# Attention on stacked queries and keys in place, with unrolled steps

### Which function is being tuned?

```python
def xattn(query, ctx):                       # query = layernorm(x)
    q = (query @ Wq + bq).reshape(B, S, H, Dk).transpose(0, 2, 1, 3)
    k = (ctx @ Wk + bk).reshape(B, S, H, Dk).transpose(0, 2, 1, 3)
    v = (ctx @ Wv + bv).reshape(B, S, H, Dk).transpose(0, 2, 1, 3)
    scores = einsum('bhqd,bhkd->bhqk', q, k) / sqrt(Dk)
    out = einsum('bhqk,bhkd->bhqd', softmax(scores), v)
    return out.transpose(0, 2, 1, 3).reshape(B, S, D) @ Wo + bo

def ffn(x):                                  # x = layernorm(x)
    rn = layernorm(x) * ln_gamma + ln_beta
    probs = softmax(rn @ gate_w.T)
    rw, sel = top_k(probs, 2)
    comb = sum(one_hot(sel, E) * rw[..., None], axis=1)
    h = gelu(einsum('nc,efc->enf', x, w1))
    return einsum('enc,ne->nc', einsum('enf,ecf->enc', h, w2), comb)

x = x + xattn(layernorm(x), ctx)
x = x + ffn(layernorm(x))
```

### What was edited?

The staging buffers, their copies and their semaphores are gone. TensorE reads each batch's slice of `q_res` and `k_res` itself and waits for the stacks' transfers before the scores of batch 0 and of batch 4. The row transfer writes its batch's slice of `q_res`. The steps of TensorE, VectorE, ScalarE and SyncE are unrolled, and so is GpSimd's loop beside them. The expert weights' broadcast, which reuses the memory of `k_res`, waits for the last transposed scores.

```diff
-                for c in range(2):
-                    step(0, c, c)
-                with eng.Fori(1, B // 2 - 1) as t:
-                    for c in range(2):
-                        step(t, c, 2 + c)
-                for c in range(2):
-                    step(B // 2 - 1, c, B - 2 + c)
+                for b in range(B):
+                    step(b // 2, b % 2, b)
...
                 sp.wait_ge(nmT_sb, both(t, c) + 1)
-                sp.dma_start(q_st[u][6:P:32, :, :], nm_T[u][:, :]).then_inc(row_in[u], 16)
+                sp.dma_start(q_res[6:P:32, :, both(t, c), :], nm_T[u][:, :]).then_inc(row_in[u], 16)
...
+                    if n == 0:
+                        sp.wait_ge(t_done, 2 * B)
...
-            with pool.Fori(0, B // 4) as t:
+            for t in range(0, B // 4):
...
-            def stack_copy(t, c, h):
-
-                after(dve, t_done, 2 * (both(t, c) - 2) + h + 1)
-                a = slice(4 * h, 4 * h + 4)
-                nc.vector.tensor_copy(k_st[c % 2][:, a, :], k_res[:, a, both(t, c), :]).then_inc(kst_done, 1)
-                nc.vector.tensor_copy(q_st[c % 2][:, a, :], q_res[:, a, both(t, c), :]).then_inc(qst_done, 1)
...
-            dve.wait_ge(stack_k[0], 16 * (SEGS - 1))
-            dve.wait_ge(stack_kp[0], 16)
-            dve.wait_ge(stack_q[0], 16 * (SEGS - 2))
-            dve.wait_ge(stack_qp, 16 * 2)
-            stack_copy(0, 0, 0)
-            stack_copy(0, 0, 1)
...
-            stack_copy(0, 1, 0)
-            stack_copy(0, 1, 1)
...
-                    stack_copy(t, c + 2, 0)
...
-                    stack_copy(t, c + 2, 1)
...
-                pe.wait_ge(kst_done, 2 * b + h + 1)
-                pe.wait_ge(qst_done, 2 * b + h + 1)
+                if h == 0 and b == 0:
+                    pe.wait_ge(stack_k[0], 16 * (SEGS - 1))
+                    pe.wait_ge(stack_kp[0], 16)
+                    pe.wait_ge(stack_q[0], 16 * (SEGS - 2))
+                    pe.wait_ge(stack_qp, 16 * 2)
+                if h == 0 and b == HALF:
+                    pe.wait_ge(stack_k[1], 16 * (SEGS - len(POOL_K1)))
+                    pe.wait_ge(stack_kp[1], 16 * len(POOL_K1))
+                    pe.wait_ge(stack_q[1], 16 * SEGS)
...
-                        last = nc.tensor.matmul(banks[:, j, i, :], q_st[u][rows64(j), 4 * h + i, :],
-                                                k_st[u][rows64(j), 4 * h + i, :], start=True, stop=True)
+                        last = nc.tensor.matmul(banks[:, j, i, :], q_res[rows64(j), 4 * h + i, b, :],
+                                                k_res[rows64(j), 4 * h + i, b, :], start=True, stop=True)
...
-                        last = nc.tensor.matmul(ps_t[:, j, i, :], k_st[u][rows64(j), 4 * h + i, :],
-                                                q_st[u][rows64(j), 4 * h + i, :], start=True, stop=True)
+                        last = nc.tensor.matmul(ps_t[:, j, i, :], k_res[rows64(j), 4 * h + i, b, :],
+                                                q_res[rows64(j), 4 * h + i, b, :], start=True, stop=True)
```

More of the change, by code:

```diff
@@ L90, in build @@
         v_res = sb("v_res", [P, B, VCOLS])
-        k_st = [sb(f"k_st{u}", [P, G, S], BF16) for u in range(2)]
-        q_st = [sb(f"q_st{u}", [P, G, S], BF16) for u in range(2)]
         mx = [sb(f"mx{u}", [P, 2, G]) for u in range(2)]
@@ L156, in build @@
         vproj_done, v_done = sem("vproj_done"), sem("v_done")
-        kst_done, qst_done = sem("kst_done"), sem("qst_done")
         row_in = [sem(f"row_in{u}") for u in range(2)]
@@ L904, in scores @@
                 b = both(t, c)
-                u = c % 2
-                pe.wait_ge(kst_done, 2 * b + h + 1)
-                pe.wait_ge(qst_done, 2 * b + h + 1)
+                if h == 0 and b == 0:
[7 more added lines that the diff above has]
+                    pe.wait_ge(stack_q[1], 16 * SEGS)
                 if banks is ps_s:
```

### Where does the old version spend its time?

The page is one execution under the profiler, slowest core; times in us unless marked ns, Lnnn a source line. Parts: engine busy times, 40 slices in busy tenths (PEclk is TensorE's granted clock), DMA queues, the critical chain, the costliest instruction groups (busy, mean ns, idle before and its releaser), DMA issues.

```text
span 144.6 us, 2707 instructions
## 1 busy us (share of the span) xinstructions
PE 116.6 (81%) x828; PEld 91.0 (63%) x828; DVE 108.8 (75%) x228; ACT 70.3 (49%) x107; POOL 79.1 (55%) x116
## 2 busy tenths in 40 slices
PE   0449423733999999999999989999898899999790
PEld 0117312222988888887889878776585588888480
DVE  4595899999858786787844774679599992995812
ACT  4033330206153544445465466999976568659100
POOL 6646799997000616345273741973565593994800
PEclk9999995555799999999999999999999999999999
DMA  4799998023400000000000000444400004444202
GB/s 124 211 349 232 224 294 190 0 68 79 118 2 0 7 0 5 5 2 2 0 5 0 2 5 16 146 143 142 138 0 0 0 9 145 145 145 145 73 0 75
DMA packets 9466, 11.73 MB, mean 81 GB/s; under 512 B 1040, under 2 KB 8016, under 8 KB 9456
## 3 DMA queue, kind: packets, MB, share of 16 engines
q1 hardware_dynamic: 9216, 10.95, 26.3%
q0 software_dynamic: 240, 0.66, 1.9%
HBM read 7.84 MB, written 0.56 MB: 58 GB/s over the span
## 4 chain that ended last, share of the span: by engine, by line
PE 57%; DVE 27%; ACT 7%; issue 4%; DMA 2%; POOL 1%; DVEq 0%; ACTq 0%
PE ps L950 22%; PE ps L1046 10%; PE ps L1033 10%; DVE xn L580 4%; DVE mx L637 3%; DVE h_lo L820 3%; DVE k_st L611 3%; PE ps L1054 2%; PE ps L926 2%; DMA x_all<-in_x 2%; ACT rest L538 2%; PE ps L913 2%; DVE q_st L612 2%; ACT h_hi L544 1%; PE ps L869 1%
## 5 line engine op out<-in xcount | busy, mean ns | idle before, releaser
L950 PE MATMUL ps<-v_res,prob 128*128 128x128 f32 (+1 forms) x256 | 36.9, 290 | 0.0
L426 POOL TENSOR_TENSOR y_T<-y_w,y_T 128x512 f32<-128x512 f32 x14 | 27.6, 1970 | 14.8 <-DVE y_w L829 14.0
L950 PEld LDWEIGHTS ps<-v_res,prob 128*128 128x128 f32 x256 | 31.9, 197 | 2.2 <-issue 0.2
L820 DVE TENSOR_TENSOR h_lo<-rest,h_hi 128x1024 fp32r<-128x1024 f32 x16 | 22.3, 1391 | 4.7 <-ACT h_hi L544 4.6
L469 ACT ACTIVATE prob<-ps 128x1024 f32<-128x1024 f32 x16 | 16.4, 1023 | 18.7 <-PE ps L926 18.5
L308 POOL TENSOR_TENSOR rs<-mv,consts 128x1 f32<-128x1 f32 (+2 forms) x13 | 2.6, 201 | 35.2 <-DVE mv L680 33.1
L538 ACT ACTIVATE rest<-ps 128x1024 f32<-128x1024 f32 x16 | 16.4, 1022 | 8.2 <-PE ps L1033 6.0
L637 DVE TENSOR_REDUCE mx<-ps 128x8 f32<-128x1024 f32 x16 | 19.4, 1216 | 0.6 <-PE ps L913 0.6
L544 ACT ACTIVATE h_hi<-rest 128x1024 fp32r<-128x1024 f32 x16 | 17.0, 1060 | 0.6
L1046 PE MATMUL ps<-h_hi,w_hi 128*128 128x512 f32 x32 | 13.2, 413 | 2.3 <-issue 2.3
L829 DVE TENSOR_TENSOR y_w<-ps,k_res 128x512 f32<-128x512 f32 x16 | 11.0, 685 | 4.3 <-DMA k_res<-comb_T_dram 2.6
(11 more groups left out here) (110 smaller groups left out, 197.5 us busy)
## 6 DMA issues: line engine op xcount, KB each, us to landing
k_res<-comb_T_dram SPq DMA_DIRECT2D x8, 512.0 KB, 3.7
q_res<-q_part SPq DMA_DIRECT2D x10, 128.0 KB, 2.7
k_res<-k_part SPq DMA_DIRECT2D x9, 128.0 KB, 4.3
w_raw<-in_w1T SPq DMA_DIRECT2D x1, 1024.0 KB, 9.9
w_raw<-in_w2T SPq DMA_DIRECT2D x1, 1024.0 KB, 7.6
x_all<-in_x SPq DMA_DIRECT2D x2, 256.0 KB, 4.4
ctx_T<-in_ctxT SPq DMA_DIRECT2D x2, 256.0 KB, 4.9
out<-x_all SPq DMA_DIRECT2D x4, 128.0 KB, 1.9
```

What stands on the lines that cost most here:

```text
L426: nc.gpsimd.tensor_tensor(y_T[:, ch, :], y_w[u][:, :], y_T[:, ch, :], ALU.add).then_inc(yT_done, 1)
L820: nc.vector.tensor_tensor(h_lo[v][:, :, :], h_sb[u][:, :, :], h_hi[v][:, :, :], ALU.subtract)\
L950: last = nc.tensor.matmul(ps_o[h][:, VW * i:VW * i + WIN], prob[h][:, head % 2, head // 2 % 4, :], v_res[:, both(t, c), VW * head:VW * hea ...
```

### How long did it take before?

| what | value |
|---|---|
| median of the timed runs | 147.48 us (146.45 to 147.74) |
| span of the profiled execution | 144.6 us (its own device time is not listed apart from the three runs) |
| TensorE matmul busy | 116.6 us (81%) |
| VectorE busy | 108.8 us (75%) |
| GpSimd busy | 79.1 us (55%) |
| ScalarE busy | 70.3 us (49%) |
| chain that ended last | PE 57%, DVE 27%, ACT 7%, issue 4% |

### What did the forecast say?

VectorE's staging copies were taken to bound the stretch before the first attention step, TensorE the steps themselves. Removing 5.99 us of copies, less 0.5 us exposed, gains about 5.5 us: 141.9 us, range 140.0 to 143.8 us.

### Faster or slower?

The edit saved 3.4% of the run time.

The changed kernel took 142.62 us (median; 141.1 to 145.1) against 147.30 us before (146.45 to 147.74). The ratio is 0.966, with a 95% interval of 0.960 to 0.972; it leaves out the run of 145.1 us, in which the chip was in the slower of two states. The profiled execution took 142.85 us and spans 140.6 us, 4.0 us less than the span before.

What follows compares the result with a forecast made beforehand.

Steps and rivals of the forecast that it cites:

- What the copies cost ahead of the first step: Before the first attention step, VectorE's staging copies of batch 0 (3.91 us) and batch 1 (2.08 us) vanish: 5.99 us gained.
- 0.3 us of matmuls exposed: Before the first step, the first maxima now wait for TensorE's scores, whose matmuls give back 0.3 us.
- 0.2 us for work that comes closer together: Before the first step, score groups and row transfer of batch 0 come closer together, giving back 0.2 us.
- Copies in the steps cost nothing: Inside the attention steps TensorE sets the pace, so removing VectorE's staging copies there gains nothing.
- The clock: TensorE's clock, 0.75 granted in 34.5 to 42 us: full clock earlier (up to 1.5 us more), or slow part moves too.
- The rest moves as a block: Weight splits, gate and expert layer start from the end of attention and should shift together.

### Why was the prediction right, and where its steps missed?

The forecast was 141.9 us, from a gain of about 5.5 us; measured were 142.62 us and a ratio of 0.966. The direction, the range and the main cause held. The main cause is the row of staging copies on VectorE ahead of the first attention step: with these eight copies, for batches 0 and 1, alone put back, the kernel took 147.27 us, as against 147.30 us before the change and 142.62 us after it. Unrolling is not the cause: with every copy put back and the loops still gone it took 147.79 us. Below, the turn is the matmul that transposes batch 1's negated maxima ahead of the first attention step; a normalization starts with the reciprocal of `rden`, once the products of its batch are done.

- **What the copies cost ahead of the first step: held.** The forecast took 5.99 us from the chain of waits, and all of it did lie on the path. It is a price of the place more than of the operation: copies of one shape took 0.28 us at best and 2.59 us at worst. The 2.59 us one began at 20.55 us, while a GpSimd addition ran from 19.74 to 22.10 us and a fill of `y_T` from 22.02 to 22.99 us, and ended at 23.14. In the two unrolled kernels with this copy it began at 20.50 and 20.45 us, took 2.70 us, and ended 0.16 and 0.15 us behind the fill, against 0.15 us here. The Trainium skill ("SBUF — State Buffer", section "SBUF: two separate sides") says that VectorE in its two-port modes and GpSimd take one port pair in turn, each for a whole instruction. That the copy was held up behind GpSimd agrees with that, but it ended behind the second of the two operations, which began 1.5 us after it; no run here moved GpSimd's work, so the reason is not shown.

- **"0.3 us of matmuls exposed": mis-sized.** The first maxima started 2.81 us earlier, not 3.91: 1.10 us were given back. The forecast held that the transfers into the stacks had landed by 20.5 us, and they had: the last query transfer took 4.5 us from its issue at about 15.8 us. But a landing at about 20.4 us, a further 0.25 us to the first score matmul and 0.63 us of scores already put the first maxima 0.7 us behind the 20.55 us at which the copies began. The other 0.4 us came from the transfer itself, which landed at 20.75 us in the changed kernel, where TensorE stood for 1.40 us after its transposes. Why it landed later is open: the same transfer took 3.8 to 5.8 us in seven kernels with the loads of the expert weights at their old place or only the second one moved. With both loads issued behind it, it took 3.7 us, the scores followed the transposes after 0.18 us, the maxima started 0.86 us earlier, and the kernel took 140.74 us; one trace at the edge of that spread does not show that the loads were the cause. Moving the second load alone left the transfer at 4.76 us.

- **"0.2 us for work that comes closer together": mis-sized.** From the first maxima to the turn the kernel before took 10.10 us, with 2.08 us of copies, and the kernel after 8.71 us. So 0.69 us came back. VectorE's remaining operations got longer: the third part of the keys 1.14 us instead of 0.80, the two small multiplications 0.78 instead of 0.43. GpSimd splits weights beside both, in both kernels; that this is the reason is not shown.

- **"Copies in the steps cost nothing": wrong.** The share of busy time suggested this: TensorE was busy 25.48 of 26.00 us. But it was so in the kernel after too (25.51 of 26.00), with more matmuls done. In unrolled kernels the stretch from the first to the seventh normalization took 38.79 us with copies, both with all of them and with those of batches 2 to 7 alone, and 37.63 or 37.64 us in the five without. That is 1.16 us. In one step, 0.56 us of it, a copy of 0.82 us delays the maxima, and the next scores need their banks; for the rest no such wait shows. With the copies of batches 2 to 7 alone put back, the kernel took 144.62 us. Against the looped kernel the change gained 0.66 us there, since the loop with copies took 38.29 us; unrolling with the copies kept made that stretch 0.50 us longer.

- **The clock: left open, and it went the unfavourable way.** TensorE's clock was at its lower level of 1.2 GHz from about 21.1 to 38.2 us before the change and from about 19.6 to 36.7 us after it; ahead of the fall TensorE had idled for 2.50 us before its transposes in the one and for 1.53 us in the other. The rise to 2.4 GHz came 1.5 us earlier and the turn 4.2 us earlier, so 6.3 us behind the turn were at the lower level instead of 3.6. The first step took 8.73 us from the turn to its normalization against 7.79. Kernels whose turn stood where it was before differ in the same way: with every copy put back and the loops gone 4.3 us were at the lower level and this cut took 8.06 us, with the first eight copies alone put back 5.6 us and 8.46 us. So the cut goes roughly with the time at the lower level, and that the change is what delayed the rise is not shown. With matmuls that nobody reads keeping TensorE busy, the clock stayed at 2.4 GHz, this cut took 7.10 us and the kernel 141.55 us. The Trainium skill ("TensorE: Matmul & The Clock Gate", Part 1) says that the point where the clock rises differs from run to run of one kernel; the rises at 38.2, 38.9 and 40.2 us in the three kernels with a turn at 34.6 us are in line with it, though none of them was profiled twice.

- **"The rest moves as a block": held.** From the seventh normalization to the end it was 63.96 us before and 63.88 us after.

So the sum came near in part by luck, because errors offset each other. Ahead of the first step 1.79 us were given back where 0.5 us were allowed, and 0.94 us more went between the turn and the first normalization; against that stand 0.66 us gained in the steps and 0.08 us behind them. The span shows 4.0 us of gain, 1.5 us less than forecast; the medians of the timed runs differ by 4.7 us. The 0.7 us between them may lie in which executions were profiled: runs of the kernel before whose spans were 144.5 to 144.9 us took 146.48 to 146.68 us, so its profiled span of 144.6 us belongs to one of its quicker runs, while the changed kernel was profiled in a run of 142.85 us, a little above its median.

### What carries over to other kernels?

Work that an engine does on data another engine could read in place costs what it delays, so look for it in the stage where its engine ends the waits; in this kernel eight copies ahead of the pipelined steps were worth 4.65 us, and the twenty-four in the steps 1.2 us. A stage where TensorE is 98% busy can still be lengthened by VectorE: compare the period of the steps and the count of matmuls, not only the busy share. One trace is one draw: the last query transfer took 3.8 to 5.8 us with the same transfers queued ahead of it, and the clock rose 3.6, 4.3 and 5.6 us behind a turn at the same place. When copies are taken away, the next releaser is what they hid; here it was a transfer that had landed at about 20.4 us, only 0.2 us ahead of the first copy, and the work behind it.

### What did the runs show of the hardware?

- The same 128x512 bf16 copy on VectorE took 0.28 us at best and 2.59 to 2.70 us where it began beside a long GpSimd operation; it then ended 0.15 to 0.16 us behind the GpSimd operation that followed, in three traces.
- A 128 KB transfer into strided partitions took 3.8 to 5.8 us to land in seven kernels with the same transfers queued ahead of it, and 3.7 us in one with a 1 MB load taken from ahead of them. A transfer of 8 KB landed 5.06 us after its data was ready when a 1 MB load had been issued ahead of it.
- TensorE was at 1.2 GHz for 3.6 us behind the turn in the kernel before and for 6.3 us in the kernel after, and the cut that begins there was 0.9 us longer. Where the turn had not moved it was 3.6, 4.3 and 5.6 us. Fifteen unread matmuls in the idle stretches kept the clock at 2.4 GHz.
- Unrolling cut the ten products behind the output projection from 1.25 to 1.12 us a step, and yet bought nothing while the copies stayed.
